# A second buffer for the states that VectorE weighs with C, in a kernel of two expert layers around a Mamba scan

## Chip, core and metric

The kernel runs on one core of one Trainium2 chip. The metric is the device time of one execution in microseconds. Three runs of the kernel before gave 606.31, 607.74 and 608.8 us, a median of 607.74.

## What is computed

Tokens are 2048 rows (8 sequences of 256) of 128 values. A feed-forward layer with 8 experts (two chosen per token), then a Mamba layer, then the feed-forward layer again. The change lies in the Mamba layer, whose core is this scan over 256 steps, for 256 channels d and 16 states n:

```
def step(h, inp):
    dt_t, b_t, c_t, u_t = inp
    a_bar = jnp.exp(dt_t[:, :, None] * a_diag)
    h = a_bar * h + (dt_t * u_t)[:, :, None] * b_t[:, None, :]
    y = jnp.einsum('bdn,bn->bd', h, c_t) + D * u_t
    return (h, y)
```

So each state n has its own decays, its own drive (dt u b) and its own weight c; y is the sum over n of the states weighed with c.

## The kernel before

The scan stage works in 64 steps, m = 0 to 63 (`MS`). Step m handles state n = m % 16 for chunk m // 16 of 512 tokens, all 256 channels at once, as a tile of 128 partitions x 1024 (two halves of the channels by 512 tokens). Every step has five pieces of work:

- **decays**: ScalarE, `decay_of(m)`, L694, one exponential over the tile.
- **drive**: in three steps of four, ScalarE scales rows (`scale_rows`, L676, four instructions) and TensorE turns them into PSUM with eight transposes (`turn_drive`, L924). In the steps with m % 4 = 3 GpSimd multiplies the drive instead (`drive_of`, L465).
- **scan**: VectorE, `scan(m)`, L1283, one instruction over the tile. It needs the decays and the drive, and one of five state buffers (`STATES`).
- **weighing with C**: GpSimd, `weigh`, L475, in three steps of four (the 48 `POOL_READS`), with a row of C that SyncE loads (`c_of`, L346) into one of four rows of `c_row` (`C_ROWS`). In the steps with m % 4 = 3 VectorE does it (the 16 `DVE_READS`), L1292, with the row of C that TensorE has spread into PSUM bank 6 (`spread_c`, L931). GpSimd writes into four buffers in turn; VectorE writes always into one, `read`.
- **adding to y**: TensorE, `add(m)`, L956, eight transposes that accumulate in PSUM.

Each engine runs its list in the order in which it is written, and waits at semaphores. On VectorE, step m is: `scan(m)`; then, if m - 1 is one of its reads, `weigh(m - 1)`; in some steps `gate` (L1301, two instructions) or `add_x` (L1308). `add_x` comes at m % 16 = 12, right behind the weighing. VectorE's weighing waits for `scan_done`, for `c_spread`, and for `y_added` of its own previous read, four steps back, since that one must be out of the single buffer.

On TensorE, iteration m is: `turn_drive(m + 2)`, which waits until scan m is done; then pieces that stand in single steps of each chunk (`turn_gated` L968 at steps 4 and 6, `out_project` L975 at step 10, `flip_later` L905, `start_y` L942); `spread_c(m + 1)` if m + 1 is a read of VectorE; and `add(m - 3)` (`ADD_LAG`). So around the VectorE read of step m the order of TensorE is: turn_drive(m + 1), [turn_gated or out_project], spread_c(m), add(m - 4), turn_drive(m + 2), add(m - 3). The add(m - 4) is that of VectorE's previous read, for which weigh(m) waits, and turn_drive(m + 2) is what scan(m + 2), the next instruction of VectorE after the weighing, needs.

On GpSimd the order in a group of four steps is weigh(4q), drive_of(4q + 3), weigh(4q + 1), weigh(4q + 2). SyncE's list has c_of(4q), b_of(4q + 3), c_of(4q + 1), c_of(4q + 2), and stands still at a load whose row isn't free.

`w_in`, the input weights of the Mamba layer (2 KB per partition), is read by TensorE in `u_project` and `z_project` ahead of the scan stage and by nothing later.

Of the kernel before, what the change touches and what calls it, by code (L numbers as in the profile page):

```python
# [11 lines left out]
P = 128  # L12
# [4 lines left out]
GW = GT * P  # L17
# [3 lines left out]
DI = 256  # L21
NH = DI // P
# [18 lines left out]
MS = NG * NS  # L41
STATES = 5
B_ROWS = 2
C_ROWS = 4
POOL_RING = 4
ADD_LAG = 3

# [6 lines left out]
def pool_weighs(m):  # L54

    return m % 4 != 3
# [5 lines left out]
DVE_READS = [m for m in range(MS) if not pool_weighs(m)]  # L62


def macaron(nc, a, out):
    ctx = ExitStack()
    with ctx:
        def sb(name, shape, dt=F32):
            return ctx.enter_context(nc.sbuf_tensor(name, shape, dt))

        def sem(name):
            return ctx.enter_context(nc.semaphore(name))
# [8 lines left out]
        tT = sb("tT", [P, NT * P])  # L81
# [49 lines left out]
        act = sb("act", [P, 2, FI])  # L131
        actT = sb("actT", [P, 2, FI])

        w_in = sb("w_in", [P, 2 * DI])
        conv_w = sb("conv_w", [P, NH, KC])
        cols = sb("cols", [P, 3, NH])
        w_x = sb("w_x", [P, NH, DR + 2 * NS])
# [11 lines left out]
        high_of = hots[:, NA * (P + STEPS):NA * (P + 3 * STEPS)].rearrange("p (c a n) -> p c a n", c=NA, a=2)  # L149
        c_row = sb("c_row", [P, C_ROWS, GW])  # L150
        x_dbl = down_w[0:DT_ROWS].rearrange("p e i d -> p (e i d)")[:, 0:NT * P]
# [18 lines left out]
                 down_w[:].rearrange("p e i d -> p (e i d)")[:, NT * P + NH * GW:]]  # L170
        decay_sb = [t[:].rearrange("p a n -> p (a n)") for t in (sg, act)]
        halves_t = tT[:].rearrange("p (s n) -> p s n", s=2)
        read = tT[:, 0:NH * GW]

        sp_exp = [dtu[:, :, bass.ts(g, GW)] for g in range(NG)]
        sp_relu = [dt[:, :, GB * g:GB * (g + 1), :] for g in range(NG)]
# [22 lines left out]
        mamba_in = sem("mamba_in")  # L199
# [69 lines left out]
        b_in = [sem(f"b_in{b}") for b in range(B_ROWS)]  # L269
        c_in = [sem(f"c_in{b}") for b in range(C_ROWS)]  # L270
        c_spread = sem("c_spread")
# [7 lines left out]
        y_added = sem("y_added")  # L279
# [27 lines left out]
        def _(sp):  # L307
# [6 lines left out]
            sp.dma_start(gate_w[:], a["gate_w"]).then_inc(big_in, 16)  # L314
            sp.dma_start(up_w[:], a["up_w"]).then_inc(big_in, 16)
            sp.dma_start(down_w[:], a["down_w"]).then_inc(big_in, 16)
            sp.dma_start(w_in[:], a["w_in"]).then_inc(mamba_in, 16)
            sp.dma_start(conv_w[:], a["conv_w"]).then_inc(mamba_in, 16)
            sp.dma_start(cols[:], a["cols"]).then_inc(mamba_in, 16)
            sp.dma_start(w_x[:, :, 0:DR], a["w_dtlr"]).then_inc(mamba_in, 16)  # L320
# [7 lines left out]
            def rows_of_b_and_c():  # L328
# [12 lines left out]
                def c_of(m):  # L341
                    k = POOL_READS.index(m)
                    sp.wait_ge(bc_stored[m // NS], 16)
                    if k >= C_ROWS:
                        sp.wait_ge(pool_read_done, k - C_ROWS + 1)
                    sp.dma_start(c_row[:, k % C_ROWS, :], bc_rows[NS + m % NS, bass.ts(m // NS, GW)].partition_broadcast(P))\  # L346
                        .then_inc(c_in[k % C_ROWS], 16)

# [375 lines left out]
        def _(pe):  # L724
            t = nc.tensor
# [208 lines left out]
            def y_block(i, h):  # L934

                return bank[:, 4 + i // 2, bass.ts(NH * (i % 2) + h, P)]
# [8 lines left out]
            def add(m):  # L945
                if pool_weighs(m):
                    k = POOL_READS.index(m)
                    pe.wait_ge(pool_read_done, k + 1)
                    src = pool_read[k % POOL_RING]
                else:  # L950
                    k = DVE_READS.index(m)
                    pe.wait_ge(read_done, k + 1)
                    src = read
                for i in range(GT):
                    for h in range(NH):
                        ins = t.matmul(y_block(i, h), src[:, bass.ds(h * GW + i * P, P)], ident[:], is_transpose=True,  # L956
                                       start=False, stop=(m % NS == NS - 1), skip_group_check=True)
                ins.then_inc(y_added, 1)
# [31 lines left out]
            for m in range(MS):  # L990
                c, j = m // NS, m % NS
                if c > 0 and j == 3:
                    start_y(c)
                if m + 2 < MS and turned_drive(m + 2):
                    turn_drive(m + 2)
                if c > 0 and j in (4, 6):
                    turn_gated(c - 1, (j - 4) // 2)
                if c > 0 and j == 10:
                    out_project(c - 1)
                if m in (0, 3):  # L1000
                    flip_later(1, m // 3)
                for q in range(2, NG):
                    if m in (NS * (q - 1) - 3, NS * (q - 1)):
                        flip_later(q, (m % NS == 0) * 1)
                if m + 1 < MS and not pool_weighs(m + 1):
                    spread_c(m + 1)
                if m >= ADD_LAG and (m - ADD_LAG) % NS != NS - 1:
                    add(m - ADD_LAG)
                if c > 0 and j == 1:
                    add(m - 2)  # L1010
            for m in range(MS - ADD_LAG, MS):
                add(m)
# [7 lines left out]
        def _(dve):  # L1020
            v = nc.vector
# [264 lines left out]
            def weigh(m):  # L1286
                k = DVE_READS.index(m)
                dve.wait_ge(scan_done, m + 1)
                dve.wait_ge(c_spread, k + 1)
                if k >= 1:  # L1290
                    dve.wait_ge(y_added, DVE_READS[k - 1] + 1)
                v.tensor_tensor(read.rearrange("p (h t) -> p h t", h=NH),  # L1292
                                state[m % STATES].rearrange("p (h t) -> p h t", h=NH),
                                bank[:, 6, :].unsqueeze(1).to_broadcast([P, NH, GW]), ALU.mult).then_inc(read_done, 1)

# [14 lines left out]
            for m in range(MS):  # L1310
                scan(m)
                if m > 0 and not pool_weighs(m - 1):
                    weigh(m - 1)
                if m >= NS and m % NS == 2:
                    gate(m // NS - 1)
                if m >= NS and m % NS == 12:
                    add_x(m // NS - 1)
            if not pool_weighs(MS - 1):
                weigh(MS - 1)
# [43 lines left out]
```

## Time and profile before

| what | value |
|---|---|
| median of three runs | 607.74 us |
| the profiled execution, its time | 611.07 us |
| its span, first to last instruction | 609.3 us |
| mean granted clock of TensorE | 0.853 of full speed |
| busy, whole span: TensorE matmul / VectorE / ScalarE / GpSimd | 77% / 69% / 61% / 54% |

In the profile, PE is TensorE's matmul side and PEld its weight load, DVE is VectorE, ACT is ScalarE, POOL is GpSimd, SPq is SyncE's issue of transfers. An idle time in brackets is that of the engine just before the row's work, with what ended it. Times of rows are microseconds from the start of the span. Neighbouring instructions of an engine overlap by about 0.1 us in the records, so an interval from start to start can be that much shorter than a duration.

### The profile page before, as it was taken

The page shows a single profiled execution, that of the slowest core. Times are in us where ns is not written, and L with a number is a line of the kernel's source. Part 1 is how long each engine was busy: PE and PEld are TensorE (multiplying, and loading weights), DVE is VectorE, ACT ScalarE, POOL GpSimd, SP SyncE. Part 2 cuts the span into 40 slices and gives each one's busy share as a digit, 9 for nine tenths or more (in the row PEclk, how much of TensorE's full clock was granted, in tenths as well). Part 3 has the DMA queues.
Part 4 walks back from the last instruction along what each step waited for, and adds up shares of the span by engine and source line. Part 5 has one row for each costly group of instructions (what it writes and reads, how often), then busy time and mean ns, then how long its engine had stood idle before and what let it go on. Part 6 is the DMA issues. An engine that isn't in the chain of part 4 may idle for free.

```text
span 609.3 us, 11014 instructions
## 1 busy us (share of the span) xinstructions
PE 469.8 (77%) x3478; PEld 423.0 (69%) x3478; DVE 419.6 (69%) x917; ACT 368.7 (61%) x660; POOL 326.3 (54%) x242
## 2 busy tenths in 40 slices
PE   3634999999906956898889879896561799999960
PEld 2523999999903525787778767785461699999960
DVE  7995444444449979999899898894989344444425
ACT  4513666666504899989889888861730566666610
POOL 1014777777320004999997887881002677677630
PEclk9855999999967996889798797798755699999995
DMA  8610111112050021344333422310920111111206
GB/s 302 254 40 22 44 46 48 42 50 47 21 138 1 9 80 42 95 106 102 105 86 94 107 77 88 102 37 17 396 70 1 40 44 50 40 47 51 40 21 193
DMA packets 34153, 48.69 MB, mean 80 GB/s; under 512 B 5870, under 2 KB 22579, under 8 KB 33330
## 3 DMA queue, kind: packets, MB, share of 16 engines
q1 hardware_dynamic: 29106, 38.66, 20.9%
q0 software_dynamic: 4992, 9.32, 5.9%
q8 instruction: 31, 0.51, 0.3%
q14 instruction: 24, 0.20, 0.1%
HBM read 40.36 MB, written 8.52 MB: 80 GB/s over the span
## 4 chain that ended last, share of the span: by engine, by line
PE 50%; DVE 31%; issue 6%; ACT 6%; DMA 4%; POOL 1%; SPq 0%; DVEq 0%; POOLq 0%; ACTq 0%
PE bank L794 24%; PE bank L805 11%; DVE hid L1283 4%; PE bank L924 3%; DVE stats L1033 3%; DVE x L1208 3%; PE bank L956 2%; PE bank L931 2%; DVE actT L1283 2%; DVE aT L1283 2%; DVE down_w L1283 2%; DVE normed L1044 2%; PE bank L784 2%; DVE dtu L1142 1%; PE bank L975 1%
## 5 line engine op out<-in xcount | busy, mean ns | idle before, releaser
L1167 DVE TENSOR_TENSOR actT<-bank,sg 128x512 f32<-128x512 f32 x78 | 53.9, 691 | 118.3 <-PE bank L794 115.4
L421 POOL DMA_INDIRECT rows<-t_rows,source x78 | 82.2, 1054 | 52.8 <-issue 26.1
L794 PE MATMUL bank<-tT,x 128*128 128x128 f32 x832 | 106.2, 283 | 1.7 <-DVE tT L1174 1.7
L794 PEld LDWEIGHTS bank<-tT,x 128*128 128x128 f32 x832 | 101.2, 199 | 3.1 <-DVE tT L1174 3.1
L429 POOL DMA_INDIRECT y_rows<-y_row,dest x78 | 79.1, 1015 | 41.0 <-DVE y_row L1182 21.2
L676 ACT ACTIVATE up_w<-gate_w,y_row 128x256 f32<-128x256 f32 x192 | 81.3, 495 | 6.9 <-PE bank L924 6.8
L556 ACT ACTIVATE sg<-bank 128x512 f32<-128x512 f32 x78 | 46.6, 597 | 61.9 <-PE bank L794 61.9
L805 PE MATMUL bank<-down_w,actT 128*128 x624 | 82.6, 275 | 0.1
L924 PE MATMUL bank<-ident,up_w 128*128 128x128 f32 x384 | 59.1, 306 | 23.4 <-DVE hid L1283 7.2
L805 PEld LDWEIGHTS bank<-down_w,actT 128*128 128x128 f32 x624 | 75.8, 192 | 0.4 <-issue 0.4
L924 PEld LDWEIGHTS bank<-ident,up_w 128*128 128x128 f32 x384 | 50.8, 160 | 27.9 <-issue 27.9
L564 ACT ACTIVATE x<-gate_w 128x512 f32 x52 | 32.8, 630 | 53.4 <-DVE source L1160 33.2
L794 PE MATMUL bank<-tT,aT 128*128 128x128 f32 x416 | 50.7, 275 | 0.0
L409 POOL TENSOR_TENSOR dtu<-dtu,iota_lane 128x1248 bf16<-128x1248 bf16 x2 | 4.6, 2276 | 85.3 <-DVEq L1138 85.3
L733 PE MATMUL bank<-ident,normed 128*128 128x128 f32 x80 | 17.8, 363 | 39.9 <-issue 16.0
L794 PEld LDWEIGHTS bank<-tT,aT 128*128 128x128 f32 x416 | 48.5, 192 | 0.0
L733 PEld LDWEIGHTS bank<-ident,normed 128*128 128x128 f32 x80 | 12.7, 190 | 43.9 <-issue 24.9
L451 POOL TENSOR_TENSOR dtu<-dt,u 128x1024 f32<-128x1024 f32 x3 | 7.1, 2372 | 64.2 <-DVEq L1255 64.2
L956 PEld LDWEIGHTS bank<-ident,tT 128*128 128x128 f32 x224 | 31.0, 166 | 13.4 <-issue 12.4
L1174 DVE TENSOR_SCALAR tT<-bank,ln_cols 128x128 f32<-128x128 f32 x78 | 31.2, 402 | 12.8 <-PE bank L784 12.8
L465 POOL TENSOR_TENSOR x<-dtu,normed 128x1024 f32<-128x1024 f32 x16 | 38.0, 2376 | 0.0
L956 PE MATMUL bank<-ident,tT 128*128 128x128 f32 x224 | 36.3, 319 | 0.8 <-POOL tT L475 0.8
(183 smaller groups left out, 1006.6 us busy)
## 6 DMA issues: line engine op xcount, KB each, us to landing
c_row<-bc_rows SPq DMA_DIRECT2D x48, 256.0 KB, 3.3
gate_w<-in_gate_w SPq DMA_DIRECT2D x2, 2048.0 KB, 8.7
up_w<-in_up_w SPq DMA_DIRECT2D x2, 2048.0 KB, 13.1
down_w<-in_down_w SPq DMA_DIRECT2D x2, 2048.0 KB, 17.8
normed<-bc_rows SPq DMA_DIRECT2D x16, 256.0 KB, 4.3
t_rows<-normed SPq DMA_DIRECT2D x2, 1024.0 KB, 5.3
normed<-y_rows SPq DMA_DIRECT2D x8, 256.0 KB, 4.5
x<-y_rows SPq DMA_DIRECT2D x8, 256.0 KB, 5.4
```

The lines of the kernel that those rows point to most:

```text
L421: g.indirect_dma_start(out=rows[:, b, :], out_offset=None, in_=t_rows, in_offset=bass.IndirectOffsetOnAxis(ap=source[:, n:n + 1], axis=0), ...
L429: g.indirect_dma_start(out=y_rows, out_offset=bass.IndirectOffsetOnAxis(ap=dest[:, n:n + 1], axis=0), in_=y_row[:, b, :], in_offset=None, ...
L465: g.tensor_tensor(drive[k % 2].rearrange("p (h t) -> p h t", h=NH), dtu[:, :, bass.ts(c, GW)], b_row[:, k % B_ROWS, :].unsqueeze(1).to_bro ...
L556: s.activation(sg[:, m % 2, :], bank[:, m % 2, :], ACT.Silu).then_inc(silu_done, 1)
L564: s.activation(w_now[n % W_RING][:, k, :], whole[:, bass.ds(e, 1), :].rearrange("p a n -> p (a n)"), ACT.Copy).then_inc(w_ready, 1)
L676: ins = s.activation(scaled[k % 2][:, i, :], dtu_turned[:, GT * c + i, :], ACT.Copy, scale=bc_turned[:, GT * c + i, m % NS:m % NS + 1])
L794: ins = t.matmul(bank[:, 2 * k + m % 2, bass.ts(i, P)], w_now[n % W_RING][:, k, bass.ts(i, P)], tile[:, n % TILES, :], start=True, stop=True)
L805: ins = t.matmul(bank[:, 4 + m % 2, 0:D], actT[:, m % 2, bass.ts(i, P)], down_w[:, bass.ds(e, 1), i, :].rearrange("p a n -> p (a n)"), sta ...
L924: ins = t.transpose(slot_bank[m % 2][:, h, bass.ts(i, P)], scaled[k % 2][:, i, bass.ts(h, P)], ident[:])
L956: ins = t.matmul(y_block(i, h), src[:, bass.ds(h * GW + i * P, P)], ident[:], is_transpose=True, start=False, stop=(m % NS == NS - 1), ski ...
L1167: v.tensor_tensor(actT[:, m % 2, :], bank[:, 2 + m % 2, :], sg[:, m % 2, :], ALU.mult).then_inc(mul_done, 1)
L1283: v.tensor_tensor_scan(out=state[m % STATES], data0=decays, data1=drives, initial=0.0, op0=ALU.mult, op1=ALU.add).then_inc(scan_done, 1)
```

## The change

VectorE gets a second buffer, `second_read`, and uses `read` and it in turn (`reads[k % 2]`). Its k-th weighing then waits for `y_added` of its read before the previous one, eight steps back. The second buffer (4 KB per partition) takes the place of `w_in`, which becomes a view of its first half, and of the fourth row of `c_row` (2 KB): `C_ROWS` falls from 4 to 3, so SyncE's k-th load of a row of C waits for GpSimd's weighing k - 3 and no longer k - 4. No instruction is added or taken away but the one wait of VectorE's second weighing and one of SyncE's fourth load.

```diff
-C_ROWS = 4
+C_ROWS = 3
@@
-        w_in = sb("w_in", [P, 2 * DI])
+        second_read = sb("second_read", [P, NH * GW])
+        w_in = second_read[:, 0:2 * DI]
@@
-        read = tT[:, 0:NH * GW]
+        reads = [tT[:, 0:NH * GW], second_read[:]]
@@
-            sp.dma_start(w_in[:], a["w_in"]).then_inc(mamba_in, 16)
+            sp.dma_start(w_in, a["w_in"]).then_inc(mamba_in, 16)
@@ def add(m)
-                    src = read
+                    src = reads[k % 2]
@@ def weigh(m), VectorE
-                if k >= 1:
-                    dve.wait_ge(y_added, DVE_READS[k - 1] + 1)
-                v.tensor_tensor(read.rearrange("p (h t) -> p h t", h=NH),
+                if k >= 2:
+                    dve.wait_ge(y_added, DVE_READS[k - 2] + 1)
+                v.tensor_tensor(reads[k % 2].rearrange("p (h t) -> p h t", h=NH),
                                 state[m % STATES].rearrange("p (h t) -> p h t", h=NH),
                                 bank[:, 6, :].unsqueeze(1).to_broadcast([P, NH, GW]), ALU.mult).then_inc(read_done, 1)
```

## Rows read from the trace of the kernel before

**Rows 1.** The page, its head: span and count of instructions.
```profile
span 609.3 us, 11014 instructions
```

**Rows 2.** Stage table: length, busy us (instructions) per engine, clock, DMA, GB/s.
```profile
235.00:420.00 185.00, 160.98 (x1094) 138.31 (x1092) 168.44 (x93) 152.37 (x280) 156.65 (x67) 0.88 0.31 83
...
296.00:304.00 8.00, 7.62 (x33) 5.85 (x34) 6.17 (x5) 6.88 (x13) 8.00 (x4) 0.60 0.35 95
...
311.00:315.00 4.00, 4.00 (x30) 3.12 (x29) 3.15 (x3) 3.43 (x6) 3.08 (x2) 1.00 0.54 143
```

**Rows 3.** Waits of VectorE, scan stage: total us, times, longest.
```profile
DVE tT L1292 <- PE bank L956: 8.4, 8, 2.0
```

**Rows 4.** Timeline of VectorE, 302 to 326 us: start, length, work, [idle before].
```profile
302.04 1.22 DVE L1292 TENSOR_TENSOR tT<-actT,bank 128x1024 f32<-128x1024 f32 x1 [1.23 <-PE bank L956]
303.75 2.29 DVE L1283 TENSOR_TENSOR_SCAN hid<-act,bank 128x1024 f32<-128x1024 f32 x1 [0.48 <-PE bank L924]
...
324.22 1.22 DVE L1292 TENSOR_TENSOR tT<-hid,bank 128x1024 f32<-128x1024 f32 x1 [0.21 <-PE bank L956]
325.56 2.29 DVE L1283 TENSOR_TENSOR_SCAN actT<-act,bank 128x1024 f32<-128x1024 f32 x1
```

**Rows 5.** The chain that ended last, 296 to 304 us.
```profile
296.38 1.06 PE bank L924 x8
297.44 0.57 PE bank L968 x4
298.01 2.00 PE bank L931 x2
300.01 1.90 PE bank L956 x8
301.91 1.72 PE bank L924 x8
```

**Rows 6.** Timeline of VectorE around a weighing with add_x behind it.
```profile
310.34 2.26 DVE L1283 TENSOR_TENSOR_SCAN actT<-act,bank 128x1024 f32<-128x1024 f32 x1
313.45 1.22 DVE L1292 TENSOR_TENSOR tT<-aT,bank 128x1024 f32<-128x1024 f32 x1 [0.85 <-PE bank L956]
314.59 0.68 DVE L1308 TENSOR_TENSOR x<-bank,x 128x512 f32<-128x512 f32 x1
315.19 2.28 DVE L1283 TENSOR_TENSOR_SCAN down_w<-sg,bank 128x1024 f32<-128x1024 f32 x1
```

**Rows 7.** Timeline of TensorE at the same place.
```profile
311.18 1.12 PE L931 MATMUL bank<-down_w,ident 32*128 32x512 f32 x2
...
312.23 1.09 PE L956 MATMUL bank<-ident,tT 128*128 128x128 f32 x8
...
313.15 1.04 PE L924 MATMUL bank<-ident,up_w 128*128 128x128 f32 x8
```

**Rows 8.** Timeline of ScalarE and GpSimd after it.
```profile
317.50 0.18 ACT L691 ACTIVATE bank<-ones 128x4 f32<-128x4 f32 x1 [1.51 <-DVE down_w L1283]
...
324.14 2.38 POOL L475 TENSOR_TENSOR up_w<-aT,c_row 128x1024 f32<-128x1024 f32 x1 [1.87 <-DVE aT L1283]
```

**Rows 9.** Timeline of the stage's end: GpSimd, VectorE's scan 61, TensorE.
```profile
404.75 2.38 POOL L475 TENSOR_TENSOR up_w<-hid,c_row 128x1024 f32<-128x1024 f32 x1 [1.99 <-DVE hid L1283]
...
407.09 2.39 POOL L465 TENSOR_TENSOR x<-dtu,normed 128x1024 f32<-128x1024 f32 x1
407.20 2.27 DVE L1283 TENSOR_TENSOR_SCAN hid<-sg,bank 128x1024 f32<-128x1024 f32 x1
...
409.61 2.35 POOL L475 TENSOR_TENSOR normed<-hid,c_row 128x1024 f32<-128x1024 f32 x1
...
411.92 2.35 POOL L475 TENSOR_TENSOR tT<-aT,c_row 128x1024 f32<-128x1024 f32 x1
...
414.33 1.97 PE L956 MATMUL bank<-ident,tT 128*128 128x128 f32 x16 [0.81 <-POOL tT L475]
```

**Rows 10.** Landing times of the rows of C, then of B, in the scan stage.
```profile
DMA to landing us min/median/max: 3.0/3.2/4.2
...
DMA to landing us min/median/max: 4.1/4.3/4.8
```

## The prediction

> **What bounds the kernel now.** I read the page first for the span [rows 1], then the stage table, then who waited for whom on VectorE, then the timelines and the chain at each of those waits. The change touches only the scan stage, which lasts about 185 us; there VectorE is busy for 168.4 us, GpSimd for 156.7, ScalarE for 152.4 and TensorE for 161.0 at a mean clock of 0.88 [rows 2]. The reader is to see two things there. VectorE has the most work, so a wait of VectorE is a candidate for lost time. But the others have so little less that a wait taken from VectorE may stand on another engine a microsecond later.
>
> The wait that the change takes away is plain in the list of waits: VectorE's weighing (L1292) waited 8 times in 16 for TensorE's adding to y (L956), 8.4 us in all, 2.0 at most [rows 3]. That is the ceiling of what the edit can give directly: 1.4% of the time. Whether it comes back depends on what the next instruction of VectorE waits for, so I sorted the eight places by that.
>
> **Kind one: five places in which TensorE is itself late.** The first is that at 302.04: 1.23 us of idle, the weighing, and then 0.48 us more of idle before the scan, for TensorE's L924 [rows 4]. The chain shows why: from 296.38 on it runs through TensorE alone, turn_drive(24), turn_gated, spread_c(23) for 2.00 us, add(19) for 1.90, turn_drive(25) for 1.72, and only then the scan at 303.75 [rows 5, 4]. The weighing isn't on the chain. The granted clock was 0.60 over this stretch, that is at its lower level (1.2 GHz) for most of it; in the stretch around 313 it was 1.00 (2.4 GHz) and the same spread, add and turn took 1.12, 1.09 and 1.04 us [rows 2, 7]. With the second buffer weigh(23) no longer waits for add(19). It still needs spread_c(23), done at 300.01, and VectorE free from scan 24, at 302.04 - 1.23 = 300.81. So it starts 1.23 us earlier and ends near 302.0. But scan(25) needs turn_drive(25), which stands behind add(19) in TensorE's list and ends at 301.91 + 1.72 = 303.63 whatever VectorE does [rows 5]. The scan starts at 303.75 as before. **Gain: 0.** The 1.23 us change their name, from a wait for L956 ahead of the weighing to a wait for L924 behind it. Three later places repeat this: a long wait at the lower clock with a second short wait for L924 behind it. The fifth is the one of 0.21 us at 324.22, where the scan follows at 325.56, 1.34 us after the weighing's start, against 1.14 us from the start of the weighing to the next instruction in the unhindered case [rows 4, 6]: there too the scan starts when turn_drive is done, not when the weighing is. Gain 0.
>
> **Kind two: three places with add_x behind the weighing.** In step 12 of chunks 1 to 3, out_project delays spread and add, at the full clock, and the weighing waits 0.85 us, at 313.45 and in the two places that repeat it. Here VectorE has more to do before the next scan than TensorE: weighing and add_x, which take 315.19 - 313.45 = 1.74 us, against turn_drive(29), which ends at 313.15 + 1.04 = 314.19, 1.00 us before the scan that needs it starts [rows 6, 7]. With the second buffer the weighing starts when scan 28 ends, at 310.34 + 2.26 = 312.60; its spread is done at 311.18 + 1.12 = 312.30 [rows 6, 7]. Then add_x comes at 313.74 and scan 29 at 314.34, behind turn_drive's 314.19. **Gain: 0.85 us in each of the first two.** It isn't absorbed soon after: ScalarE's next decays waited 1.51 us for this very scan, and GpSimd's queue ran dry for 1.87 us before its weighing of scan 32 [rows 8], so both can follow a shift of 0.85 us; TensorE's next turns wait for scans too.
>
> **The third such place is near the end, and gives little.** The stage ends through GpSimd: weighing 60 starts at 404.75, when scan 60 is done, then drive 63, weighings 61 and 62 back to back until 411.92 + 2.35 = 414.27, and then TensorE adds and waits 0.81 us for that [rows 9]. Scan 60 lies before the third gain. Scan 61 ends at 407.20 + 2.27 = 409.47 and its weighing starts at 409.61, while GpSimd was free at 407.09 + 2.39 = 409.48 [rows 9]. So scan 61 coming 0.85 us earlier brings only 409.61 - 409.48 = 0.13 us. I take 0.1.
>
> **The sum:** 0.85 + 0.85 + 0.1 = 1.8 us. The eight other weighings didn't wait for L956, and change nothing.
>
> **The price: three rows of C in place of four.** SyncE's load k now waits for GpSimd's weighing k - 3. Between the end of that and the start of weighing k lie always two weighings and one drive: from the end of weighing 60 at 407.13 to the end of weighing 62 at 414.27 it was 7.1 us [rows 9], the least that it can be. A row of C landed after 3.0 to 4.2 us, a row of B after 4.1 to 4.8 [rows 10]. The margin is 7.1 - 4.2 = 2.9 us or more. The load of B that stands behind a load of C in SyncE's list is held up with it; it is needed one GpSimd operation later than that C, so its margin is 7.1 + 2.35 - 4.8 = 4.6 us. Cost: 0; if the cover were gone, each microsecond of late landing would be one on GpSimd, and only where it isn't already waiting for a scan. The bounds for this edit are 0 (it only makes loads later, so it can't gain) and, if each of the 15 groups of four steps behind the first lost the difference between the longest and the usual landing, 15 x (4.8 - 3.2) = 24 us; the margin of 2.9 us puts it at 0. That w_in shares its place costs nothing: TensorE's last read of it lies ahead of the stage, and its load is as before. The buffer's new address has no row; I take 0, as VectorE's scans into buffers in different tensors all take 2.26 to 2.29 us [rows 4, 6].
>
> The profiled execution took 611.07 us, 3.3 over the median of the runs, for a span of 609.3. The gain is a difference within it: 609.3 - 1.8 = 607.5 of span; from the median, 607.74 - 1.8 = **605.9 us**, 0.3% less.
>
> **The rivals.**
> - *The buffer gives all that the wait held.* Then 607.74 - 8.4 = 599.3 us. For it: VectorE is the busiest engine, and the wait is its largest of the stage. Against it: in five places of eight the next scan's wait for L924 is bound to take its place [rows 4, 5]. For more of it to be real, turn_drive would have to stand before add in TensorE's list, and it doesn't. Chance 0.06. The Trainium skill, in its first page, Trainium Kernel Development and Optimization, section Best Practices, advises "Double-buffer for performance"; taken as a rule it would say 599.3, and this trace speaks against it at five of the eight places.
> - *TensorE's clock falls in fewer places.* Each of the four long places of kind one exists because the clock fell: the first lost 1.23 + 0.48 = 1.7 us [rows 4]. A shift of the work against the moments at which the clock changes may spare two of them: 605.9 - 3.4 = 602.5 us. Chance 0.14.
> - *It falls in more, and the kernel is slower.* The same mechanism to the other side, in the spread, add and turn blocks that ran at the full clock: one such block at the lower clock adds 2.00 - 1.12, 1.90 - 1.09 and 1.72 - 1.04 us, 2.4 in all, of which 1.7 showed in VectorE's idle time. It decides from the second block on (605.9 + 3.4 = 609.3, over the time before), and is slower by over 0.5% from the third: 605.9 + 5.1 = 611.0 us. For it: nothing in the rows fixes the places; the clock was low at 296 and full at 311 with much the same list of work [rows 2]. Against it: TensorE's own list and its waits stay the same at the five places. Chance 0.10.
> - *Nothing arrives:* another queue absorbs the 0.85 us twice, as GpSimd does at the end. 607.7 us. Chance 0.15; GpSimd and ScalarE have 1.5 us and more in hand behind the first place [rows 8], which speaks against it.
> - *GpSimd waits for rows of C.* Needs landings of over 7.1 us, where 4.2 was the longest. 0.02, with a time of perhaps 612.
>
> **How the numbers follow.** Forecast 605.9 with a chance of 0.53. The three runs before spread by 2.5 us, so about 0.5%, 3.0 us, is what a measurement of this kernel can tell from no change: faster means under 604.7, slower over 610.8. Faster: 0.06 + 0.14 = 0.20 and 0.01 of the forecast's own scatter; slower: 0.10 + 0.02 less 0.01; the rest, 0.68, within. The range takes in the spared clock falls at the low end, 602.5, and at the high end one to two more of them and the spread of the runs, 609.5.
>
> **What would show it right or wrong.** In the changed kernel's list of waits the item L1292 for L956 should be all but gone, and that of L1283 for L924 should have grown by 5 or 6 us. At the add_x places scan, weighing and add_x should follow without idle. In the chain TensorE's spread, add and turn at the lower clock should stand as before. GpSimd should still never wait for a transfer. The forecast is wrong if scans after the weighing don't wait for L924, if the stage shortens by over 4 us with the clock unchanged, or if GpSimd's waits name a load.

## The result, and the profile after

The changed kernel took 604.10 us (median of 20 executions, 600.33 to 608.29) against 607.74 for the kernel before (20 executions, 605.96 to 610.25): a ratio of 0.9938, 95% interval 0.9919 to 0.9956, so 0.4% to 0.8% faster. The forecast was 605.9, with most of the chance on "within 0.5%". The sign is right and the range holds the time, but 604.10 lies just under the 604.7 at which the prediction lets "faster" begin, a case to which it gave 0.21, and the gain of 3.6 us is twice the sum of 1.8, which lies outside the interval of the gain, 2.7 to 4.9 us.

The two profiled executions differ by more: spans of 609.3 and 599.3 us. They are single draws, a slow one of before (611.07 us, above its 20 others) and a quick one of after (601.07 us). The stage table shows where they differ. Columns as in [rows 2]; the stretches are up to the first scan, from it to the last gate, to the end of add_x, and the rest; first of after, then of before.

```profile
0.00:236.84 236.84, 173.46 (x1257) 153.11 (x1258) 148.75 (x463) 131.49 (x228) 86.77 (x97) 0.85 0.24 73
236.84:408.25 171.41, 148.93 (x1076) 129.53 (x1075) 164.41 (x90) 148.96 (x275) 156.37 (x67) 0.92 0.33 93
408.25:415.09 6.84, 3.36 (x24) 2.70 (x24) 1.98 (x4) 2.48 (x3) 0.00 (x0) 1.00 0.00 0
415.09:599.30 184.21, 135.03 (x1123) 131.62 (x1123) 103.50 (x362) 85.31 (x156) 82.95 (x79) 0.82 0.27 84
```

```profile
237.10:416.33 179.23, 157.57 (x1076) 135.38 (x1075) 165.48 (x89) 149.38 (x275) 156.58 (x67) 0.88 0.32 86
416.33:424.80 8.47, 4.99 (x24) 4.23 (x24) 1.98 (x3) 2.48 (x3) 0.00 (x0) 0.80 0.00 0
```

The scan stage is 179.23 - 171.41 = 7.8 us shorter, with a granted clock of TensorE of 0.92 in place of 0.88. The 1.6 us of the next stretch are the clock of this one execution (1.00 against 0.80) and belong to no edit: in a second trace of the changed kernel (after_again, below) the stretch takes 8.35 us at a clock of 0.80.

The waits of VectorE in the stage, after (columns as in [rows 3]):

```profile
DVE hid L1284 <- PE bank L925: 2.0, 1, 2.0
DVE tT L1293 <- issue: 1.4, 1, 1.4
DVE aT L1302 <- PE bank L957: 1.2, 1, 1.2
```

The 8.4 us of [rows 3] are gone. But the waits for the turn (L925 here, L924 before) didn't grow by 5 or 6 us, as the prediction had it: they were 2.0 us in all and are 2.7, 2.0 us once and 0.7 in two short ones. To see why, take the places one by one. The first is as forecast, in the chain and the timeline of after:

```profile
297.91 2.00 PE bank L932 x2
299.91 1.90 PE bank L957 x8
301.81 1.72 PE bank L925 x8
```

```profile
300.45 1.20 DVE L1293 TENSOR_TENSOR second_read<-actT,bank 128x1024 f32<-128x1024 f32 x1
303.65 2.29 DVE L1284 TENSOR_TENSOR_SCAN hid<-act,bank 128x1024 f32<-128x1024 f32 x1 [2.00 <-PE bank L925]
```

The same spread, add and turn at the lower clock as in [rows 5]; the weighing goes early, and the scan starts at 303.65 where it was 303.75 [rows 4] (66.8 us behind the first scan, before 66.7): 1.23 + 0.48 us of idle have become 2.00 us under another name. The add_x place is as forecast too, now without idle:

```profile
312.39 1.19 DVE L1293 TENSOR_TENSOR tT<-aT,bank 128x1024 f32<-128x1024 f32 x1
313.51 0.68 DVE L1309 TENSOR_TENSOR x<-bank,x 128x512 f32<-128x512 f32 x1
314.20 2.29 DVE L1284 TENSOR_TENSOR_SCAN down_w<-sg,bank 128x1024 f32<-128x1024 f32 x1
```

From the start of scan 28 (310.22) to that of scan 29 it is 3.98 us, against 4.85 in [rows 6]: 0.87 us less. What the prediction lacks comes behind it: the four later places in which TensorE was late (steps 32, 40, 48 and 56) have vanished, with TensorE at the full clock there; what is left in their stead is 0.21 us at step 53 and 1.38 us at step 60. This is one quick execution: in after_again step 57 loses 1.75 us, and steps 13 and 28 lose 1.49 and 0.55.

### The profile page after: what moved, and what is told of

Read it like the earlier page. It is cut to its first block, busy times and chain, and to the rows that moved or that the text cites. A ratio compares the mean times of both kernels' runs of the same rounds, so it can differ in the third digit from the quotient of the medians.

```text
span 599.3 us, 11015 instructions
## 1 busy us (share of the span) xinstructions
PE 460.8 (77%) x3478; PEld 417.0 (70%) x3478; DVE 418.6 (70%) x917; ACT 368.2 (61%) x660; POOL 326.1 (54%) x242
## 4 chain that ended last, share of the span: by engine, by line
PE 49%; DVE 31%; ACT 7%; issue 7%; DMA 4%; POOL 1%; SPq 0%; DVEq 0%; POOLq 0%; ACTq 0%
PE bank L795 24%; PE bank L806 11%; DVE hid L1284 4%; DVE stats L1034 3%; DVE x L1209 3%; PE bank L925 2%; ACT up_w L677 2%; PE bank L957 2%; DVE aT L1284 2%; DVE actT L1284 2%; DVE normed L1045 2%; DVE down_w L1284 2%; PE bank L932 2%; PE bank L785 2%; DVE dtu L1143 2%
## 5 line engine op out<-in xcount | busy, mean ns | idle before, releaser
L925 PE MATMUL bank<-ident,up_w 128*128 128x128 f32 x384 | 55.0, 291 | 25.0 <-DVE hid L1284 7.0
L925 PEld LDWEIGHTS bank<-ident,up_w 128*128 128x128 f32 x384 | 47.3, 152 | 29.3 <-issue 29.3
L565 ACT ACTIVATE x<-up_w 128x512 f32 x52 | 31.9, 613 | 0.0
L785 PE MATMUL bank<-ident,rows 128*128 128x128 f32 x78 | 21.8, 285 | 13.0 <-DMA rows<-t_rows,source 13.0
```

Source lines behind the costliest of these rows:

```text
L565: s.activation(w_now[n % W_RING][:, k, :], whole[:, bass.ds(e, 1), :].rearrange("p a n -> p (a n)"), ACT.Copy).then_inc(w_ready, 1)
L785: t.transpose(bank[:, 6 + m % 2, 0:P], rows[:, m % RING, :], ident[:]).then_inc(in_turned, 1)
L925: ins = t.transpose(slot_bank[m % 2][:, h, bass.ts(i, P)], scaled[k % 2][:, i, bass.ts(h, P)], ident[:])
```

## The experiments

All times are medians, ratios are to the kernel before on the same chip with 95% intervals; before was 608.13 us in the first four, 607.70 in the next four and 607.38 in the last.

### Which edit pays: the two kinds of places, and the rows of C

**wait_at_addx** puts the old wait back where add_x follows, **free_at_addx** everywhere else (the same lines with 1 and 2 exchanged):

```diff
-                if k >= 2:
-                    dve.wait_ge(y_added, DVE_READS[k - 2] + 1)
+                back = 1 if m % NS == 11 else 2
+                if k >= back:
+                    dve.wait_ge(y_added, DVE_READS[k - back] + 1)
```

> The changed kernel, but VectorE's weighing in step 12 of a chunk (the one with add_x behind it) waits again for the read of four steps back. Theory of the prediction (the gain of a place is what VectorE's list takes beyond TensorE's turn, so it lies at the add_x places alone): the gain is gone, the ratio to the kernel before is 1.000 (0.998 to 1.002), 607 to 608.5 us, and the weighing waits 0.85 us again at the three places. Rival, the late places of kind one pay too (a weighing out of the way lets TensorE's lower clock cost less): about half or more of the measured 0.6% stays, 604.5 to 606 us.

> The other half: the second buffer is used in turn, but only the weighings with add_x behind them wait for the read of eight steps back; all others wait for that of four steps back. Theory of the prediction: all of the direct gain stays, 1.8 us, 605 to 606.5 us, ratio 0.997, and as low as the changed kernel within the scatter. Rival, kind one pays: it keeps less than half of what the changed kernel gains, 606.5 us or more if that kernel repeats 604.

**rows3** is the kernel before with `C_ROWS = 3` alone:

> The kernel before with three rows of C and nothing else. Theory: no cost, ratio 1.000, 607 to 608.5 us, and no wait of GpSimd for a transfer, since 7.1 us lie between the issue that a row allows and its use. Rival, later loads matter: slower by up to 2 us. A third possibility, that loads spread otherwise over time make TensorE or the others faster: faster by 1 us or more, which would explain what the changed kernel gained beyond 1.8 us.

**after_again** is the changed kernel once more:

> The changed kernel once more, beside the other three on the same chip. Theory of the prediction alone: 605.9 us, ratio 0.997. If the measured 604.1 (0.9938) repeats, more than the add_x places pay, and the trace should say where: either the granted clock of TensorE in the scan stage stays above the 0.88 of the kernel before, or L925 delays the scans behind the weighings by less than the waits removed.

Measured: wait_at_addx 606.46 us, 0.9975 (0.9956 to 0.9994). free_at_addx 603.43, 0.9937 (0.9911 to 0.9963). rows3 607.86, 1.0000 (0.9981 to 1.0018). after_again 603.76, 0.9919 (0.9890 to 0.9949).

So the third row of C costs nothing, and in its trace the rows landed after 3.0 to 4.2 us as before. The changed kernel's gain repeats (0.6% to 0.8%), and the add_x places alone bring all of it within the intervals. There the prediction looked in the right place but counted too little: 4.7 us between the medians of free_at_addx and before (3.8 by the ratio) where it had 1.8. The other weighings alone bring 1.7 us (1.5 by the ratio) where it had 0. Its interval just excludes a gain of nothing. So neither the prediction's theory (no gain here) nor its rival (half the gain or more) is clearly borne out by wait_at_addx, while free_at_addx speaks for the theory's place and against its size.

### What hangs on an add_x place: TensorE's pause two steps later

Across the traces one place sorts the kernels. After the add_x of chunk 2, TensorE runs out of work and waits for scan 46. With the old wait (before, timeline of TensorE; first of these rows) that pause is 2.11 us, and the spread, the add and the turn behind it run at the lower clock; in after (second) the pause is 1.25 us and they run at the full one. In after_again (third) the pause is 1.25 us too, but only the spread is spared: the clock falls at the add.

```profile
365.41 1.51 PE L924 MATMUL bank<-ident,up_w 128*128 128x128 f32 x8 [2.11 <-DVE hid L1283]
366.85 2.07 PE L931 MATMUL bank<-down_w,ident 32*128 32x512 f32 x2
368.85 1.97 PE L956 MATMUL bank<-ident,tT 128*128 128x128 f32 x8
370.61 1.92 PE L924 MATMUL bank<-ident,up_w 128*128 128x128 f32 x8
```

```profile
360.31 1.06 PE L925 MATMUL bank<-ident,up_w 128*128 128x128 f32 x8 [1.25 <-DVE hid L1284]
361.31 1.12 PE L932 MATMUL bank<-down_w,ident 32*128 32x512 f32 x2
362.36 1.09 PE L957 MATMUL bank<-ident,tT 128*128 128x128 f32 x8
363.29 1.04 PE L925 MATMUL bank<-ident,up_w 128*128 128x128 f32 x8
```

```profile
361.33 1.06 PE L925 MATMUL bank<-ident,up_w 128*128 128x128 f32 x8 [1.25 <-DVE hid L1284]
362.32 1.12 PE L932 MATMUL bank<-down_w,ident 32*128 32x512 f32 x2
363.37 1.85 PE L957 MATMUL bank<-ident,tT 128*128 128x128 f32 x8
365.01 1.92 PE L925 MATMUL bank<-ident,up_w 128*128 128x128 f32 x8
```

The pause is shorter by the 0.86 us that VectorE no longer loses at the add_x place. It is 2.11 us in the four traces with the old wait (before, rows3, wait_at_addx, and wait_at_43 below), and VectorE then loses 1.82, 1.63, 1.89 and 2.08 us at steps 48 and 49; it is 1.25 us in after, after_again and free_at_addx, and the loss is 0, 0.41 and 0.45 us. So a fall comes behind the shorter pause in two of these three traces as well, but later, and the loss is small because the turn and the spread had run at the full clock.

The sorting has a second possible cause, which these traces can't separate. The four of the first group had also fallen to the lower clock eight steps earlier, behind the pause at step 38, and lost 2.2 us there at steps 40 and 41; the three of the second had not. Up to that point wait_at_43 does nothing that the changed kernel doesn't do, so its 2.2 us there aren't the work of its edit. All this is a reading of traces. Three kernels test it.

**wait_at_43** puts the old wait back at that one place (`back = 1 if m == 2 * NS + 11 else 2`).

> The changed kernel with the old wait back in one place alone, the weighing of step 43 (add_x of chunk 2 behind it). In the traces so far TensorE then pauses 2.11 us before its turn in step 46, and 1.25 us where the wait is gone, and the long wait around steps 48 and 49 comes only behind the pause of 2.11. Theory of the pause: the wait of 0.85 us at step 44 brings with it a pause of 2.1 us in step 46 and a loss of 1.6 to 1.9 us around steps 48 and 49, together 2 to 2.7 us over the changed kernel, 606 us. Rival, the direct 0.85 us only, with the loss at steps 48 and 49 under 0.5 us: 604.7 us.

**twice_after** lets VectorE weigh twice, with the same values, in steps 27, 43 and 59 of the changed kernel. **twice_early** does the same in early_before, a kernel shown further down, in which TensorE isn't late at either clock.

```diff
+                if m > NS and m % NS == 11:
+                    spare = v.tensor_tensor(reads[k % 2].rearrange("p (h t) -> p h t", h=NH),
+                                    state[m % STATES].rearrange("p (h t) -> p h t", h=NH),
+                                    bank[:, 6, :].unsqueeze(1).to_broadcast([P, NH, GW]), ALU.mult)
+                    settle(spare)
```

> The changed kernel, in which VectorE weighs twice in steps 27, 43 and 59 (the ones with add_x behind), with the same output, so it is held up by about 1.3 us at each of the three places. Direct cost, with the slack of 0.85 us that GpSimd gives back at the end: 1.3 + 1.3 + 0.4, about 3 us, 606.5 to 607. Theory of the pause: TensorE's pauses before the turns of steps 30 and 46 grow by the same time to 2 us and more, the clock falls behind them, and the cost is 4.5 us or more.

> The same double weighing in the kernel before with the spread and the add moved ahead of the turn. There TensorE isn't late at either clock, so by both theories only the direct cost shows, 2.5 to 3.5 us over 600.5 us. If it costs over 4.5 us as well, the multiple isn't the clock's.

Measured: wait_at_43 606.02 us, 0.9971 (0.9952 to 0.9991), 1.9 to 2.3 us over the two measurements of the changed kernel (604.10 and 603.76). By the medians one wait of 0.85 us costs about 2, as the theory has it, but its interval overlaps that of the changed kernel (0.9919 to 0.9956), so the rival's 0.85 us alone is not excluded. VectorE's timeline, of an execution of 609.52 us, the slowest of its 12, shows both parts, the 0.85 us and the 2.08 us four steps on:

```profile
358.41 1.22 DVE L1294 TENSOR_TENSOR tT<-actT,bank 128x1024 f32<-128x1024 f32 x1 [0.85 <-PE bank L957]
...
372.15 2.29 DVE L1284 TENSOR_TENSOR_SCAN down_w<-act,bank 128x1024 f32<-128x1024 f32 x1 [2.08 <-PE bank L925]
```

twice_after took 611.65 us, 1.0060 (1.0040 to 1.0080): 7.6 to 7.9 us over the changed kernel, for three delays whose direct cost was put at 3. twice_early took 603.57 us, 0.9933 (0.9909 to 0.9958): 3.1 us over early_before (600.48), by the medians and, as the two ran on different chips, by the ratios too: the direct cost and no more. So the multiple isn't in the delay. In the trace of twice_after TensorE's pause ahead of the turn in step 30 is 2.91 us, against 0.82 in after, the turn runs at the lower clock, and VectorE loses 1.99 us behind it; again at step 46:

```profile
320.01 1.88 PE L925 MATMUL bank<-ident,up_w 128*128 128x128 f32 x8 [2.91 <-DVE hid L1284]
...
367.57 1.66 PE L925 MATMUL bank<-ident,up_w 128*128 128x128 f32 x8 [2.41 <-DVE hid L1284]
```

```profile
327.42 2.29 DVE L1284 TENSOR_TENSOR_SCAN actT<-act,bank 128x1024 f32<-128x1024 f32 x1 [1.99 <-PE bank L925]
...
374.97 2.29 DVE L1284 TENSOR_TENSOR_SCAN down_w<-act,bank 128x1024 f32<-128x1024 f32 x1 [2.07 <-PE bank L925]
```

Two more falls stand in that trace, at steps 38 and 54, with losses of 2.25 and 1.90 us at steps 41 and 57, behind pauses of 2.24 and 2.14 us; no weighing was doubled just before them.

That it isn't only these traces is seen in the granted clock of every execution, on record for the whole span. Its mean is 0.865 over the 26 executions of the changed kernel and 0.861 over 75 of the kernel before, 0.861 over the 12 of wait_at_43 and 0.855 over the 12 of twice_after; in the pair with slack it is 0.876 (early_before) and 0.873 (twice_early).

In twice_early a pause of 2.41 us is there as well, and the turn behind it takes 1.94 us, at the lower clock. VectorE doesn't wait for it, since less stands between a scan and the turn that the next scans need.

### Filling the pause

**warm_before** and **warm_after** have a spare spread (the matmul of spread_c, signalling nobody) in each of the 16 iterations that spread a row of C, ahead of the turn for which TensorE pauses:

```diff
+                if m + 1 < MS and not pool_weighs(m + 1):
+                    spare_spread(m + 1)
                 if m + 2 < MS and turned_drive(m + 2):
                     turn_drive(m + 2)
```

> The kernel before, with a spare copy of every spread of C, issued just ahead of the turn that waits for a scan; it writes the same values to bank 6, which the real spread writes again, so TensorE does 1.1 us more in each of the 16 pauses and nothing waits for it. Clock theory (each long wait at steps 24, 40, 48, 56 comes from a fall of the clock in TensorE's pause of about 2.1 us): the clock in the stage rises from 0.88 to over 0.95, the 1.2 to 2.0 us waits go, only the 0.85 us at the three add_x places stay; the stage shortens by 5 us or more, 600 to 603 us. Rival, the work itself is what is late: 16 x 1.1 us more of TensorE's work makes it slower, 608 to 612 us.

> The same spare spreads in the changed kernel. Clock theory: with the clock up in both, the second buffer is worth what the prediction's sum says, 1.8 us (0.85 at two places and 0.1 at the third), so 1.5 to 2 us under the kernel before with spare spreads, not the 3.6 to 4.4 us measured without them. Rival, the add_x places pay double in themselves: the difference stays at 3.5 us or more.

Measured: 606.30 us, 0.9968 (0.9940 to 0.9996), and 603.61 us, 0.9919 (0.9891 to 0.9947). Neither theory's numbers. In its trace warm_before has a clock of 0.95 in the scan stage, the long waits at steps 24, 40 and 56 are gone and the 0.85 us ones stay at steps 44 and 60, as expected; but at step 46 the clock fell all the same, behind a spare spread and a pause of 1.06 us, and steps 48 and 49 lose 0.69 + 0.48 us. And its median gains only 1.4 us, and warm_after, at 0.92, still waits 1.91 and 2.29 us at steps 41 and 57. The two differ by 2.7 us, between the 1.8 and the 3.5 that were to be told apart. This pair is inconclusive: a pause half filled doesn't keep the clock up reliably.

### The order on TensorE

**early_before** moves both pieces that stand ahead of the late turn into the pause, **early_after** does so in the changed kernel:

```diff
+                if m + 1 < MS and not pool_weighs(m + 1):
+                    spread_c(m + 1)
+                if m >= ADD_LAG and m % 4 == 2 and (m - ADD_LAG) % NS != NS - 1:
+                    add(m - ADD_LAG)
                 if m + 2 < MS and turned_drive(m + 2):
                     turn_drive(m + 2)
...
-                if m + 1 < MS and not pool_weighs(m + 1):
-                    spread_c(m + 1)
-                if m >= ADD_LAG and (m - ADD_LAG) % NS != NS - 1:
+                if m >= ADD_LAG and m % 4 != 2 and (m - ADD_LAG) % NS != NS - 1:
                     add(m - ADD_LAG)
```

> The kernel before, with spread_c and the add of VectorE's last read moved ahead of the turn that waits for a scan, that is into TensorE's pause (in the steps with m % 4 = 2); one buffer, four rows of C. Theory that TensorE's order is the cause of the wait: no weighing waits for L956 any more, not even the 0.85 us at the add_x places, and a low clock no longer makes the next scan late; faster by 6 to 8 us, 600 to 602 us, with a single buffer. Rival, the buffer is the cause: the waits stay, 606 us or more.

> The same move in the changed kernel. If TensorE's order is the cause, the second buffer adds nothing to it: within 0.2% of the kernel before with the same move, 600 to 602 us. If the two edits cure different waits, it is faster than that by 1.5 us or more.

**early_spread_before** moves the spread alone:

```diff
+                if m + 1 < MS and not pool_weighs(m + 1):
+                    spread_c(m + 1)
                 if m + 2 < MS and turned_drive(m + 2):
                     turn_drive(m + 2)
...
-                if m + 1 < MS and not pool_weighs(m + 1):
-                    spread_c(m + 1)
```

> The kernel before with only the spread moved ahead of the turn; the add stays behind it, one buffer. The spread was 1.1 us (2.0 at the lower clock) of what stood between a scan's end and the weighing. Theory of TensorE's order: without it the add is done before the weighing is due at the full clock, so the 0.85 us waits go, and about half of the loss at the lower clock stays: 601 to 604 us. Rival, the spread isn't what was late: 606 us or more.

Measured: early_before 600.48 us, 0.9882 (0.9850 to 0.9913); early_after 600.92 us, 0.9883 (0.9853 to 0.9914); early_spread_before 599.89 us, 0.9871 (0.9846 to 0.9896). All three beat both kernels of this study, with one buffer as with two. The waits of VectorE in early_before:

```profile
DVE aT L1303 <- PE bank L956: 2.0, 1, 2.0
DVE aT L1285 <- POOL x L465: 1.0, 1, 1.0
DVE hid L1285 <- POOL x L465: 0.5, 1, 0.5
DVE actT L1285 <- POOL x L465: 0.4, 1, 0.4
DVE hid L1285 <- PE bank L924: 0.4, 1, 0.4
```

No weighing waits for the add any more, with a single buffer; the first row is the gate at the very end of the stage, which waited 1.24 us in before. The stage rows (of early_before, then of early_spread_before) show the same work for VectorE, GpSimd and ScalarE in less time, at a clock of 0.98 and 0.96:

```profile
236.09:405.10 169.01, 144.58 (x1076) 120.91 (x1075) 164.09 (x90) 148.42 (x275) 156.35 (x67) 0.98 0.34 91
```

```profile
237.54:407.89 170.35, 144.62 (x1076) 124.19 (x1075) 164.12 (x89) 148.54 (x275) 156.32 (x67) 0.96 0.33 90
```

And the place of [rows 5] in early_spread_before, timeline of TensorE: the spread fills what was a pause of 2.14 us, leaving 1.19, and the add and the turns follow at the full clock.

```profile
294.49 1.12 PE L931 MATMUL bank<-down_w,ident 32*128 32x512 f32 x2
...
296.80 1.06 PE L924 MATMUL bank<-ident,up_w 128*128 128x128 f32 x8 [1.19 <-DVE aT L1283]
...
298.13 1.04 PE L956 MATMUL bank<-ident,tT 128*128 128x128 f32 x8
...
299.01 1.04 PE L924 MATMUL bank<-ident,up_w 128*128 128x128 f32 x8
```

The spread is enough; moving the add too brings nothing that can be told apart. early_spread_before came out below the 601 to 604 us expected of it, though not every fall is gone: at step 42 the turn and out_project run at the lower clock, and the weighing at step 44 waits 1.07 us for the add.

## Why the prediction was right and wrong

- **Not all of the 8.4 us come back: right.** The sorting by what the next scan waits for held: where TensorE is late, 1.23 + 0.48 us became 2.00 us under the turn's name, and the scan started within 0.1 us of its old time. In wait_at_43, where the second buffer is free at these places, steps 41, 49 and 57 still lose 1.9 to 2.2 us each, against 1.6 to 2.2 in before. The rival at 599.3 us is refuted: no execution of the changed kernel was under 600.33. With it falls the prediction's wide reading of the advice "Double-buffer for performance" in the Trainium skill (Trainium Kernel Development and Optimization, Best Practices) as a gain of the whole wait. The item goes on "Overlap DMA with compute", so it speaks of transfers, and this wait is one of VectorE for TensorE. With TensorE's order mended, early_after gains nothing over early_before.
- **The places with add_x pay: right in place and mechanism, wrong in size.** Here is the step that failed: "Gain: 0.85 us in each of the first two. It isn't absorbed soon after". It was asked only whether the 0.85 us could be lost later, not whether they carry more. They do: a delay of VectorE costs more than its length where TensorE has no slack at the lower clock. The three delays of twice_after cost 7.6 to 7.9 us where 3 were direct, and 3.1 in twice_early, where TensorE has slack. The term of 1.8 us for the three places measured 4.7 in free_at_addx (3.8 by the ratio), with an interval that reaches from 2.2 to 5.4 us. How the surplus comes about is in part a reading of traces: the 0.85 us shorten TensorE's next pause by as much, and at step 46 the lower clock then sets in later or not at all. That this one place is worth about 2 us (wait_at_43) is what the medians say, but not clear of 0.85.
- **Kind one at 0: not quite.** Per place it held. But freeing these weighings alone (wait_at_addx) gave 0.25%, 1.7 us by the medians. The per-place losses don't show it; its one trace has three late places where before has four. Whether the earlier weighing changes where the clock falls there too was not shown.
- **The clock as a rival: right to name, wrong to keep apart.** "TensorE's clock falls in fewer places" had a chance of 0.14, as a shift against moments that nothing fixes. The granted clock did rise, from a mean of 0.861 to 0.865, and twice_after shows that delays move it, so it was at least in part a consequence of the first term, and the likeliest case should have carried some of it: with one spared fall of 1.7 us, an estimate by the prediction's own rows, 604.2. That the range holds the measured time is owed to this rival, which set its low end, and not to the sum. The opposite rival (more falls, 611 us) didn't occur in the change; twice_after, where the pauses grew, came out at 611.65.
- **Three rows of C: right.** rows3 is at 1.0000, and GpSimd's waits in the scan stage name no load in any trace with three rows.
- **The end of the stage: not tested.** In after the third add_x place itself was late for another reason (out_project at the lower clock, 1.38 us of idle), so 0.1 us can't be read from it; no run isolates it.
- **The checks named beforehand:** "L1283 for L924 should have grown by 5 or 6 us" was wrong in after, where the item grew from 2.0 to 2.7 us. In wait_at_43 and twice_after, with the clock falls back, it comes to 8.2 and 10.0 us, so it grew by 6.2 and 8.0. The sign "the stage shortens by over 4 us with the clock unchanged" did not show: the stage shortened by 7.8 us, but the clock rose with it.

## What to carry to other kernels

Before buying a buffer for a wait, look at what stands ahead of the releasing instruction on its own engine and whether it had to stand there: one matmul moved into a pause was worth 7.5 us, the buffer 3.6, and nothing more once the order was right. A wait on the busiest engine is also a pause on TensorE a few steps later; where the profile shows its clock falling behind such pauses, a term for that belongs in the sum. Here 1.8 us of waits removed gave 3.6, and 3 us of delays added cost 7.6 to 7.9. And compare kernels by medians of many executions: here two profiled ones differed by 10 us for a change of 3.6.

## What the runs showed of the hardware

In this kernel a delay of VectorE costs its own length when TensorE has slack at the lower clock (3.1 us for three doubled weighings) and about two and a half times that when it has none (7.6 to 7.9 us). Pauses of 2.1 us ahead of a turn were followed by the lower clock at some steps and by the full one at others (at step 38 it fell behind 2.14 us in wait_at_addx and stayed up behind 2.14 in after). It also fell behind short ones: in before a pause of 1.18 us at step 6 was followed by an add of 1.83 us in place of 1.09. So the pause alone doesn't decide; what else does stays open. The Trainium skill tells of the same pattern, micro-idles between groups of matmuls that make the clock swing (TensorE: Matmul & The Clock Gate, A second HAM failure mode: psum-queue depth-cycling); this case agrees in so far as the clock fell and rose several times in a stage whose pauses ahead of a turn were 0.8 to 3.0 us, and the half-filled pauses of warm_after, with falls at steps 38 and 54 and losses of 1.91 and 2.29 us at steps 41 and 57, show that it isn't cured by any filler.
